# Full-height operand splits, row-alternating projections, and a residual moved to GpSimd in a gated attention and sparse-FFN kernel

### Which function is being tuned?

```python
# x, ctx: (32, 64, 512) float32; per batch entry C=64 channels, N=512 positions
def xattn(Q, K, V, Wq, bq, Wk, bk, Wv, bv, gamma):
    q = einsum('oc,bcn->bon', Wq, Q) + bq          # Wq, Wk: 32x64
    k = einsum('oc,bcn->bon', Wk, K) + bk
    v = einsum('oc,bcn->bon', Wv, V) + bv          # Wv: 64x64
    att = softmax(einsum('bcn,bcm->bnm', q, k), -1)
    return gamma * einsum('bcm,bnm->bcn', v, att) + V
def ffn(x, c1_w, c2_w, w1, w2t):                   # 512 -> 1792 -> 512
    inter = x @ c1_w.T @ c2_w.T                    # rank 16 scores
    idx = argmax of each block of 32 scores        # one unit kept per block
    h = relu(einsum('bkm,bm->bk', w1[idx], x))
    return einsum('bk,bkm->bm', h, w2t[idx])
x = x + tanh(g_xattn) * xattn(layernorm(x), ctx, ctx, ...)
x = x + tanh(g_ffn) * ffn(layernorm(x), ...)
```

### What was edited?

Both batch entries of a pair now keep their rows; the low half goes into a second buffer plane with the same layout, so each split is one instruction over 128 partitions. A q or k projection becomes six matmuls over 64 rows, alternating between the lower and the upper row half, in place of four over 128 rows; v becomes three over 128 rows, in place of four. The split of the second score weight (`c2`) and of the rank scores (`ts`) is made by writing a high half multiplied by a 0/1 column (so zero on the rows that shall hold the high value), then subtracting it over the full height; the masked score copy moves to ACT. The scaling of the attention output joins `normed` on DVE, and the residual addition moves from DVE to POOL. All order tables are replaced as well.

```diff
 def ctx_low(p):            # POOL
-    for b in range(2):
-        hi, lo = halves(b)
-        eng.wait_ge(s_chi, 2 * p + b + 1)
-        eng.tensor_tensor(cs[lo, b, :], ct[hi, j, :], cs[hi, b, :].bitcast(F32), ALU.subtract).then_inc(s_clo, 1)
+    eng.wait_ge(s_chi, p + 1)
+    eng.tensor_tensor(cs[:, 1, :], ct[:, j, :], cs[:, 0, :].bitcast(F32), ALU.subtract).then_inc(s_clo, 1)
...
+def residual(p):           # POOL
+    eng.wait_ge(s_z, p + 1)
+    eng.wait_ge(s_att, p + 1)
+    eng.tensor_tensor(res[:, k, :], att[:, :], res[:, k, :], ALU.add).then_inc(s_res, 1)
...
 def ctx_high(p):           # ACT; xn_high likewise
-    for b in range(2):
-        hi, _ = halves(b)
-        act(cs[hi, b, :], ct[hi, j, :], ACT.Copy).then_inc(s_chi, 1)
+    act(cs[:, 0, :], ct[:, j, :], ACT.Copy).then_inc(s_chi, 1)
...
+def rank_high(p):          # ACT
+    act(ts[:, :], psM[:, 0:P], ACT.Copy, scale=c1m[:, 0:1]).then_inc(s_rhi, 1)
...
-def c2_low(r):             # DVE, called for two row groups
-    part = slice(r, r + 32)
-    low(c2s[part, :], c2raw[part, :], c2s[part, :].bitcast(F32)).then_inc(s_c2lo, 1)
+def c2_low():
+    low(c2s[:, :], c2raw, c2s[:, :].bitcast(F32)).then_inc(s_c2lo, 1)
...
 def normed(p):             # DVE
-    eng.tensor_tensor(att, psA, rows, ALU.mult)
+    eng.scalar_tensor_tensor(out=att, in0=psA, scalar=vsc[:, p % 4, 3:4], in1=rows, op0=ALU.mult, op1=ALU.mult)
-def residual(p):           # DVE
-    eng.scalar_tensor_tensor(out=res[:, k, :], in0=att[:, :], scalar=vsc[:, p % 4, 3:4], in1=res[:, k, :],
-                             op0=ALU.mult, op1=ALU.add).then_inc(s_res, 1)
...
-def rank_split(p):         # DVE
-    eng.tensor_scalar(ts[:, :], psM[:, 0:P], inv, None, ALU.mult).then_inc(s_rhi, 1)
-    eng.scalar_tensor_tensor(out=ts[64:P, :], in0=psM[64:P, 0:P], scalar=inv[64:P, :], in1=ts[64:P, :], ...)
+def rank_low(p):
+    eng.scalar_tensor_tensor(out=ts[:, :], in0=psM[:, 0:P], scalar=inv, in1=ts[:, :], op0=ALU.mult, op1=ALU.subtract)
...
+def project(o, wh, wl, v): # PE
+    for k, (w, half_of) in enumerate(((wh, 0), (wh, 1), (wl, 0))):
+        for b in range(2):
+            part = slice(b * C, (b + 1) * C)
+            last = mm(o[:, b, :], w[part, :], v[part, half_of, :], start=(k == 0), stop=(k == 2))
+    return last
 def proj_q(p):             # proj_k likewise
-    for b in range(2):
-        mm(o[:, b, :], wqh[:, :], xs[:, b, :], start=True, stop=False)
-        last = mm(o[:, b, :], wql[:, b, :], xs[:, b, :], start=False, stop=True)
+    project(bank(7 * p), wqh, wql, xs).then_inc(s_qps, 1)
 def proj_v(p):
-    for b in range(2):
-        mm(o, wvh[:, b, :], cs[:, b, :], start=(b == 0), stop=False)
-        last = mm(o, wvl[:, b, :], cs[:, b, :], start=False, stop=(b == 1))
+    mm(o, wvh[:, :], cs[:, 0, :], start=True, stop=False)
+    mm(o, wvh[:, :], cs[:, 1, :], start=False, stop=False)
+    mm(o, wvl[:, :], cs[:, 0, :], start=False, stop=True).then_inc(s_vps, 1)
```

More of the change, by code:

```diff
@@ L42 @@
 RES = 6
[L45 to L115, removed]
-             (46.58, "turn_x2"), (47.13, "res_sum"), (50.99, "rank"), (52.45, "rank_split"), (52.53, "mask", 0),
-             (54.8, "pick", 0), (55.92, "mask", 1), (57.24, "pick", 1), (59.17, "mask", 2), (59.56, "pick", 2),
-             (62.27, "mask", 3), (74.73, "pick", 3), (85.28, "turn_mask")]
@@ new lines @@
+PAIR_FIRST = [(-180.58, "power"), (-180.53, "stats"), (-171.17, "xn"), (-152.97, "ctx_high"),
+              (-152.92, "stats_sum"), (-145.1, "ctx_low"), (-145.05, "xn_high"), (-138.43, "xn_low"),
+              (-35.68, "proj_k"), (-35.57, "z_ctx"), (-33.22, "proj_q"), (-32.74, "q_high"), (-32.38, "k_high"),
+              (-12.77, "q_low"), (0.9, "k_low"), (0.95, "proj_v"), (2.5, "z_add"), (3.18, "energy", 0),
+              (3.23, "v_scale"), (3.77, "v_high"), (4.91, "energy_max", 0), (6.84, "energy_exp", 0),
+              (11.62, "p_high", 0), (16.25, "v_low"), (24.38, "energy", 1), (25.76, "energy_max", 1),
+              (29.91, "turn_v"), (29.95, "energy_exp", 1), (32.53, "turn_high", 0), (35.41, "p_high", 1),
+              (37.02, "p_low", 0), (37.41, "energy", 2), (38.62, "energy_max", 2), (38.76, "turn_high", 1),
+              (41.68, "energy_exp", 2), (42.05, "energy", 3), (42.12, "energy_max", 3), (42.99, "p_low", 1),
+              (43.87, "turn_low", 0), (45.32, "p_high", 2), (47.34, "turn_low", 1), (49.09, "turn_high", 2),
+              (49.15, "energy_exp", 3), (50.3, "recip"), (52.13, "p_low", 2), (52.37, "p_high", 3),
+              (55.92, "turn_low", 2), (56.2, "recip_out"), (56.2, "turn_high", 3), (57.12, "weigh_high"),
+              (57.34, "p_low", 3), (57.41, "turn_low", 3), (59.96, "recip_in"), (64.12, "weigh_low"),
+              (65.3, "normed"), (66.39, "residual"), (67.89, "res_stats"), (68.51, "res_sum"),
+              (68.58, "res_power"), (72.83, "y_high"), (73.95, "y"), (76.21, "y_low"), (76.78, "turn_x2"),
+              (79.65, "rank"), (80.1, "rank_high"), (82.06, "rank_low"), (85.82, "mask", 0), (88.22, "pick", 0),
+              (89.86, "mask", 1), (90.75, "pick", 1), (98.45, "mask", 2), (106.23, "pick", 2), (108.31, "mask", 3),
+              (109.12, "pick", 3), (116.01, "turn_mask"), (116.06, "load")]
@@ new lines @@
+PAIR_SECOND = [(-34.96, "power"), (-34.65, "z_ctx"), (-33.44, "load"), (-32.93, "stats"), (-30.19, "z_add"),
+               (-24.27, "ctx_high"), (-24.23, "stats_sum"), (-20.77, "xn"), (-11.33, "ctx_low"),
+               (-11.32, "xn_high"), (-9.02, "xn_low"), (-5.54, "proj_q"), (0.44, "q_high"), (1.21, "q_low"),
+               (1.71, "proj_k"), (1.9, "proj_v"), (3.54, "k_high"), (6.01, "k_low"), (7.36, "energy", 0),
+               (14.62, "v_scale"), (14.75, "v_high"), (15.3, "energy_max", 0), (15.46, "v_low"),
+               (15.6, "energy", 1), (16.24, "energy_exp", 0), (16.29, "turn_v"), (18.37, "energy_max", 1),
+               (18.49, "p_high", 0), (20.02, "energy_exp", 1), (20.25, "p_low", 0), (21.26, "energy", 2),
+               (21.36, "p_high", 1), (22.63, "energy_max", 2), (23.46, "turn_high", 0), (25.35, "turn_high", 1),
+               (26.25, "p_low", 1), (26.3, "energy_exp", 2), (26.49, "energy", 3), (27, "turn_low", 0),
+               (28.63, "energy_max", 3), (28.73, "p_high", 2), (30.39, "energy_exp", 3), (30.77, "p_high", 3),
+               (31.53, "p_low", 2), (33.62, "turn_low", 1), (33.67, "recip"), (34.09, "turn_high", 2),
+               (35.34, "turn_low", 2), (35.39, "turn_high", 3), (35.95, "recip_out"), (38.75, "p_low", 3),
+               (40.59, "turn_low", 3), (42.64, "weigh_high"), (43.3, "recip_in"), (44.21, "weigh_low"),
+               (47.18, "normed"), (47.32, "residual"), (52.97, "res_power"), (54.02, "res_stats"), (54.04, "y"),
+               (54.15, "y_high"), (54.37, "y_low"), (57.01, "res_sum"), (62.57, "turn_x2"), (63.04, "rank"),
+               (64.5, "rank_high"), (64.94, "rank_low"), (65.06, "mask", 0), (65.29, "pick", 0), (65.8, "mask", 1),
+               (66.84, "pick", 1), (70.23, "mask", 2), (70.43, "pick", 2), (70.6, "mask", 3), (72.1, "pick", 3),
+               (76.49, "turn_mask")]
@@ new lines @@
+PAIR_ITEMS = [(-52.52, "load"), (-26.22, "ctx_high"), (-17.64, "stats"), (-14.37, "power"), (-14.03, "ctx_low"),
+              (-13.8, "stats_sum"), (-11.73, "xn"), (-11.51, "xn_high"), (-7.05, "proj_k"), (-6.79, "xn_low"),
+              (-6.3, "proj_q"), (-6.06, "q_high"), (-3.09, "k_high"), (-1.9, "q_low"), (-1.29, "proj_v"),
+              (-0.83, "z_ctx"), (-0.25, "k_low"), (0.55, "v_scale"), (0.58, "energy", 0), (0.95, "z_add"),
+              (5.37, "v_high"), (5.4, "energy_max", 0), (7.68, "energy_exp", 0), (7.84, "v_low"),
+              (9.1, "p_high", 0), (10.37, "energy", 1), (11.77, "energy", 2), (12.69, "energy_max", 1),
+              (12.92, "p_low", 0), (13.23, "energy_exp", 1), (13.46, "turn_v"), (14.22, "energy_max", 2),
+              (14.75, "turn_high", 0), (15.04, "p_high", 1), (15.09, "turn_low", 0), (16.88, "energy", 3),
+              (16.93, "energy_exp", 2), (18.42, "p_low", 1), (18.87, "p_high", 2), (19.56, "energy_max", 3),
+              (21.46, "p_low", 2), (21.77, "turn_high", 1), (21.88, "energy_exp", 3), (22.19, "turn_low", 1),
+              (23.37, "recip"), (23.42, "p_high", 3), (24.06, "p_low", 3), (26.33, "turn_high", 2),
+              (26.93, "turn_low", 2), (29.34, "turn_high", 3), (29.37, "recip_out"), (29.62, "weigh_high"),
+              (29.78, "turn_low", 3), (30.43, "recip_in"), (31.37, "weigh_low"), (35.95, "normed"),
+              (39.48, "residual"), (39.84, "res_power"), (40.17, "res_stats"), (40.77, "res_sum"),
+              (41.43, "y_high"), (43.77, "y"), (46.35, "y_low"), (46.9, "turn_x2"), (50.77, "rank"),
+              (51.49, "rank_high"), (53, "rank_low"), (53.6, "mask", 0), (54.35, "pick", 0), (56.11, "mask", 1),
+              (59.16, "pick", 1), (60.51, "mask", 2), (62.03, "pick", 2), (62.15, "mask", 3), (63.28, "pick", 3),
+              (65.27, "turn_mask")]
@@ new lines @@
```

(110 more changed lines are left out.)

128 lines of the change are left out of this document (35 added, 93 removed), and 94 rows, old and new, of tables (TILE_FIRST, TILE_ITEMS, TILE_LAST, WEIGHT_ITEMS).

### What did one profiled run look like?

One profiled execution on the slowest core, in us unless ns is written; L12 is line 12 of the kernel. 1 busy time (PEld: TensorE's weight loads), 2 busy tenths in 40 slices (PEclk: granted clock), 3 DMA queues, 4 the chain that ended last, 5 costly groups with the idle time before them and its releaser, 6 DMA issues.

```text
span 574.7 us, 9242 instructions
## 1 busy us (share of the span) xinstructions
PE 477.7 (83%) x3092; PEld 305.7 (53%) x3092; DVE 469.6 (82%) x712; ACT 340.3 (59%) x584; POOL 198.1 (34%) x181
## 2 busy tenths in 40 slices
...
GB/s 253 112 203 200 248 226 202 185 142 157 125 139 128 146 156 120 137 135 140 136 141 132 141 133 140 134 147 127 145 129 170 105 141 96 137 101 45 29 0 38
DMA packets 220096, 79.34 MB, mean 138 GB/s; under 512 B 205584, under 2 KB 206224, under 8 KB 220048
## 3 DMA queue, kind: packets, MB, share of 16 engines
...
## 4 chain that ended last, share of the span: by engine, by line
PE 66%; DMA 3%; DVE 3%; issue 1%; SPq 1%; POOL 0%; DVEq 0%; POOLq 0%
PE psF L1088 8%; PE psF L1090 7%; PE psF L1089 7%; PE psF L1104 7%; PE psF L1106 7%; PE psF L1105 7%; PE psA L1035 4%; PE ring L1018 3%; DMA x<-yh 3%; PE psM L1070 2%; PE psA L1045 2%; PE psF L1085 2%; DVE ph L840 1%; PE ring L985 1%; PE ring L1005 1%
## 5 line engine op out<-in xcount | busy, mean ns | idle before, releaser
L1088 PE MATMUL psF<-x,w1s 128*128 128x256 f16 x448 | 122.4, 273 | 0.0
L1090 PE MATMUL psF<-x,w1s 128*128 128x256 f16 x448 | 122.1, 273 | 0.0
L1089 PE MATMUL psF<-x,w1s 128*128 128x256 f16 x448 | 122.1, 273 | 0.0
L662 ACT ACTIVATE pe<-ring,nmax 128x512 f32<-128x512 f32 x128 | 86.4, 680 | 24.2 <-DVE nmax L830 22.9
L840 DVE SCALAR_TENSOR_TENSOR ph<-pe,ph 128x1024 f16<-128x1024 f32 x64 | 87.3, 1363 | 1.6 <-ACT ph L673 1.3
L1104 PE MATMUL psF<-w2h,hh 128*128 128x512 f16 x224 | 85.4, 381 | 0.0
L1105 PE MATMUL psF<-w2h,hl 128*128 128x512 f16 x224 | 84.9, 379 | 0.0
L1106 PE MATMUL psF<-w2l,hh 128*128 128x512 f16 x224 | 84.9, 379 | 0.0
L1018 PE MATMUL ring<-ks,qs 128*128 128x512 f32 x128 | 48.0, 474 | 43.4 <-ACT pe L662 23.9
L830 DVE TENSOR_REDUCE nmax<-ring 128x2 f32<-128x1024 f32 x64 | 77.8, 1217 | 7.7 <-PE ring L1018 7.5
L561 POOL TENSOR_TENSOR rrstd<-rrstd,half 128x1 f32<-128x1 f32 x16 | 9.2, 577 | 187.2 <-DVE rrstd L872 187.2
(11 more groups left out here) (113 smaller groups left out, 910.8 us busy)
## 6 DMA issues: line engine op xcount, KB each, us to landing
...
pt<-ph SPq DMA_TRANSPOSE x128, 3.3
...
```

The source lines that it names most:

```text
L662: act(pe[:, n % ESLOTS, k, :], bank(7 * p + 3 + i)[:, k, :], ACT.Exp, bias=nmax[:, n % 4, k:k + 1], accum_out=ssum[:, p % 4, col:col + 1]) ...
L1088: mm(o, w1s[:, 0, c, cols], xh, start=False, stop=False)
L1089: mm(o, w1s[:, 1, c, cols], xh, start=False, stop=False)
L1090: last = mm(o, w1s[:, 0, c, cols], xl, start=False, stop=(c == NC - 1))
```

### How fast was the old version?

| | us |
|---|---|
| median of 3 runs | 579.02 |
| profiled execution, its own time | 576.5 |
| its span | 574.7 |
| TensorE (PE) busy | 477.7 (83%) |
| VectorE (DVE) busy | 469.6 (82%) |
| ScalarE (ACT) busy | 340.3 (59%) |
| GpSimd (POOL) busy | 198.1 (34%) |
| PE busy in the stretch 240 to 300 us | 59.96 of 60.00 |
| DVE busy in the stretch 0 to 60 us | 47.40 of 60.00 |
| DVE busy in the stretch 240 to 300 us | 54.44 of 60.00 |

### What did the forecast say?

The prediction took TensorE to set the time from about 180 us on (busy 59.96 of 60 us), with VectorE filled by weight preparation before that. It summed 579 + 5 - 4 = 580 us, range 566 to 600 us.

### What happened to the run time?

Run time went down by 2.4%.

The kernel after takes 563.96 us (median of 4 runs, 562.89 to 564.43) beside 577.89 us for the kernel before on the same chip: a ratio of 0.976 (95% interval 0.974 to 0.979). It is 14 us faster, where 580 us was forecast. The profiled executions took 576.5 and 563.92 us, so in the traces the difference is 12.6 us.

The account below looks back on a forecast made before the run.

Parts of the forecast that it names:

- The steady stretch, forecast 5 us slower: Projection matmuls on TensorE: between load-paced and no overlap, 0.4 us more a pair, over some 13 pairs 5 us slower.
- the opposite forecast: Projection matmuls on TensorE in the steady stretch: with full overlap 2.1 us a pair, 0.7 us less.
- The start, forecast 4 us faster: Before TensorE fills: VectorE loses some 7 us of instructions; about half shows, as DMA and handoffs also limit, 4 us faster.
- ScalarE's saving off the path: Steady stretch: what ScalarE saves is off the path while TensorE stays full; interleaved FFN matmuls cover its added score copy.
- GpSimd's saving off the path: Steady stretch: what GpSimd saves is off the path while TensorE stays full; interleaved FFN matmuls cover its added residual.
- VectorE's saving off the path in the steady stretch: VectorE's 0.74 us of residual and 0.35 us of score copy saved a pair are off the path while TensorE stays full.
- The reordering, "a few us in either direction": Told with the start: the reordering could add or remove a few us more in either direction; not in the sum.
- The way to the other side: Half-height matmuls overlap fully, 0.7 us less on 13 pairs, plus 4 us of the start: 566 us; chance of faster 0.34.

### Why was the prediction wrong?

The main cause: the change takes 10.3 us of busy time off VectorE (119.3 to 109.0 us) before the first FFN matmul, the point from which TensorE stays full; with the new order VectorE paces this start, and that matmul starts 11.4 us earlier. TensorE then goes on at nearly the old pace and carries the lead to the end, 577.89 to 563.96 us. The lead comes from two sides. Some VectorE work is gone, about 6 us of it, above all one of the two subtractions of `c2` (the second score weight) and two residual additions. And GpSimd, whose low halves became one instruction instead of two, lengthens VectorE's instructions less. With only GpSimd's halves doubled again, the same 181 VectorE instructions were busy 4.3 us longer, the first FFN matmul came 6.5 us later, and the kernel took 577.66 us: the whole gain was gone. With VectorE's removed work put back it took 577.94 us, its first FFN matmul 5.3 us later. The two delays make 11.8 us, and all old instructions in the new order make 11.1 us (first FFN matmul at 141.5 us). The two losses in total time do not add up like this: each run lost some 14 us, more than half of it behind that point, in good part in waits of TensorE that the kernels before and after hardly have. And the order is a condition: with the new instructions in the old order VectorE was as little busy (109.4 us), but waited 6.8 us longer, and the kernel gained only 3 us (574.79 us).

**The steady stretch, forecast 5 us slower.** The prediction let weight loads of 0.189 us pace the twelve half-height projection matmuls. They don't: the loads of the two row halves run beside each other as the matmuls do. From start to next start the six half-height matmuls of a q or k projection take 0.87 us on average, where four of full height took 1.05 us, and all projections of a pair cost TensorE 2.66 us, where they had cost 3.13 us (5.31 and 6.26 us a tile). The forecast had let them rise by 0.4 us a pair; the step fails in its sign. The page "TensorEngine Tiling (Array Packing)" of the Trainium skill says in its section "Key Properties" that different tiles can run weight loads and matmuls in parallel; the trace agrees, with loads of 0.183 us that start 3 and 4 ns apart in the two halves. But the opposite forecast, 0.7 us a pair less, would have failed too: of 0.95 us saved a tile only 0.22 us shows (57.46 to 57.24 us), as the spacing after the FFN score matmuls grew by 0.40 us a tile and after the attention score matmuls by 0.21 us. That is 0.9 us in four tiles and not the cause.

**The start, forecast 4 us faster.** The mechanism was right and the size was off: 11.4 us. The prediction counted some 7 us of removed VectorE instructions, which is near the 6 us measured before the first FFN matmul, and let half of it show. That half is the step that failed. In the new order VectorE paces the start: with two more `c2` subtractions its busy time there rose by 3.2 us, the first FFN matmul came 3.9 us later and the total rose by 3.2 us (567.19 us). And the prediction put at nothing what GpSimd's instructions cost VectorE: 4.3 us by the run with GpSimd's halves doubled. (Between the kernels before and after, VectorE instructions of equal count took 2.5 us less in the start.) A VectorE instruction that reads two operands from SBUF (the low half of the attention weights, `ph`) took 1.20 us where no long GpSimd operation ran beside it and 1.37 us on average where one did, in the kernel after; a reduction from PSUM (`nmax`) took 1.22 us in both cases, and the few reductions from SBUF that overlap one (`rmax`) 1.21 us as without. The page "SBUF — State Buffer" of the Trainium skill says in "Who interferes with whom" that a VectorE instruction with two SBUF inputs contends with a GpSimd instruction that reads SBUF, and that reductions do not on this chip; the trace agrees with both halves.

**ScalarE's saving off the path.** The prediction said that what ScalarE, GpSimd and VectorE save in the steady stretch earns nothing while TensorE is full. For ScalarE this held: with its high halves doubled again it was busy 6.7 us longer before the first FFN matmul, and the kernel took 564.10 us.

**GpSimd's saving off the path.** For the kernel after this failed: with GpSimd's halves doubled TensorE waited for the low half of a query split (3.9 us in four tiles), and a tile took 58.15 us, 0.9 us more. Its cost to VectorE in the start comes on top.

**VectorE's saving off the path in the steady stretch.** The step from before to after does not speak against it: the tile became 0.22 us shorter, less than TensorE's own saving. But it does not hold in general. With the work put back in the new order a tile took 58.10 us, 0.86 us more, about half of it in waits of TensorE for the score split on VectorE. That TensorE is busy nearly all the time did not mean that it had no small waits to grow.

**The reordering, "a few us in either direction".** It is worth more, but only together with the work. The new instructions in the old order took 574.79 us (first FFN matmul 137.3 us, VectorE waiting 6.8 us longer, tiles of 58.43 us); the old instructions in the new order took 584.55 us (141.5 us, tiles of 58.21 us). Each order does better with its own instructions; neither part gives the 14 us alone.

**The way to the other side.** It named 566 us, close to what came, for a reason that isn't the one: full overlap on TensorE over 13 pairs. On 13 pairs that would be 9 us; the steady stretch gave some 1.4 us (0.22 us on each of 6.5 tiles). That the number came close is luck.

Open: why the old work in the old order runs as well as it does (57.46 us a tile) while mixtures cost 0.3 to 1.2 us a tile more than the kernel after was followed to single waits only in two of the runs. No run moved the residual, the score copy or the `c2` subtraction alone, so their shares are known only from their durations.
